# An adaLN block of retention and FFN: first x on two hardware queues, turned rows in a bank of their own, FFN's first product one step later

### What does this kernel compute?

```python
mod = (silu(c) @ wmod).reshape(8, 6, 1, -1)
sa, ca, ga, sb, cb, gb = (mod[:, i] for i in range(6))   # ga, gb: magnitude at least 0.25
h = layernorm(x) * (1 + ca) + sa
x = x + ga * attn(h)
h = layernorm(x) * (1 + cb) + sb
x = x + gb * ffn(h)

def attn(x):      # 16 heads of 64, T = 2048
    q, k, v = x @ W_q.T, x @ W_k.T, x @ W_v.T
    decay = gamma[h] ** (t - s) for t >= s, else 0
    y = ((q k^T) * decay / 8) v
    y = (y - mean) / sqrt(var + eps) * gn_weight + gn_bias   # mean, var of a head over all t
    return y @ W_o.T

def ffn(x):       # 64 units, each with 16 hidden
    s = x @ Win + bin_
    g = sum_h(relu(s[..., None] * W1 + b1) * W2) + b2
    return g @ Wout + bout
```

### Which lines change?

The first x chunks 0 and 1 stay on SyncE's queue, and 2 and 3 go to ScalarE's queue ahead of one table of constants. The q weight is laid out by pieces, and x chunks 4 to 7 stand earlier among its pieces. The first turn follows the first modulation product. Turned rows of chunks 8 to 15 go to the two halves of `psY`, which the mix uses later; norm and turn move by two blocks and one block. In the last loop FFN's first product, its activations and all that follows from them come one step later, and the output is stored seven steps behind and no longer six. `POOL_T` is empty, so what hangs on it does nothing.

```diff
-NORM_AT.update({POS["k", 4 * (g - 2), 0] + 1 + 2 * i: 4 * g + i for g in (2, 3) for i in range(4)})
+NORM_AT.update({POS["k", 4 * (g - 2), 0] - 1 + 2 * i: 4 * g + i for g in (2, 3) for i in range(4)})
...
-HTURN_AT.update({POS["k", 4 * (g - 2), 0] + 3 + 2 * i: (4 * g + i,) for g in (2, 3) for i in range(4)})
+HTURN_AT.update({POS["k", 4 * (g - 2), 0] + 2 + 2 * i: (4 * g + i,) for g in (2, 3) for i in range(4)})
...
-    wq_d = din("wq", [128, 8192])
+    wq_d = din("wq", [8, 128, 1024])
...
     def ps_t(c):
-        if c >= 8:
-            return psM[:].bitcast(BF16)
-        ps = ps_b if c % 4 < 2 else psY
+        ps = ps_b if c < 8 and c % 4 < 2 else psY
         return ps[:].bitcast(BF16)[:, 1024 * (c % 2):1024 * (c % 2 + 1)]
     def ps_o(t):
-        return ps_a[:] if t >= 10 and t % 2 == 0 else psY[:]
+        return ps_a[:] if t >= 9 and t % 2 == 1 else psY[:]
...
# vector
-                if t >= 6:
-                    out_add(t - 6)
+                if t >= 7:
+                    out_add(t - 7)
...
# scalar
             sc.dma_start(kb_sb[:], kb_d[:, :]).then_inc(S["s_kb"], 16)
+            for c in (2, 3):
+                sc.dma_start(xa[c][:], x_d[128 * c:128 * (c + 1), :]).then_inc(S[f"s_x{c}"], 16)
             sc.dma_start(kf_sb[:], kf_d[:, :]).then_inc(S["s_kf"], 16)
...
-                if t >= 4 and t % 2 == 0:
-                    relu(t // 2 - 2, 0, 8)
                 if t >= 5 and t % 2 == 1:
-                    ffn_g((t - 5) // 2)
+                    relu((t - 5) // 2, 0, 8)
+                if t >= 6 and t % 2 == 0:
+                    ffn_g((t - 6) // 2)
                 ln_sd(16 + t)
-                ln2_apply(t)
-            ffn_g(5)
-            relu(6, 0, 4)
+                if t not in POOL_T:
+                    ln2_apply(t)
+            relu(5, 0, 8)
             ln_sd(31)
             turned_2(14)
+            ffn_g(5)
             ln2_apply(15)
-            relu(6, 4, 8)
+            relu(6, 0, 8)
             turned_2(15)
...
# gpsimd
             for j in range(8):
-                g.dma_start(wq[:, 1024 * j:1024 * (j + 1)],
-                            wq_d[:, 1024 * j:1024 * (j + 1)]).then_inc(S[f"s_wq{j}"], 16)
-                if j >= 4:
-                    g.wait_ge(S["a_hn"], j - 3)
-                    g.dma_start(xa[j - 4][:], x_d[128 * j:128 * (j + 1), :]).then_inc(
-                        S[f"s_xq{j - 4}"], 16)
+                g.dma_start(wq[:, 1024 * j:1024 * (j + 1)], wq_d[j, :, :]).then_inc(S[f"s_wq{j}"], 16)
+                for c in {3: (4, 5), 4: (6,), 5: (7,)}.get(j, ()):
+                    g.wait_ge(S["a_hn"], c - 3)
+                    g.dma_start(xa[c - 4][:], x_d[128 * c:128 * (c + 1), :]).then_inc(
+                        S[f"s_xq{c - 4}"], 16)
...
# sync
-            for c in range(4):
-                x_load(c)
+            x_load(0)
+            x_load(1)
...
# tensor
             def turn(c):
                 t.wait_ge(S["a_hn"], c + 1)
                 if 4 <= c < 8:
                     t.wait_ge(S["a_hT"], c - 3)
+                elif c >= 8:
+                    t.wait_ge(S["a_hT"], c - 1)
+                    t.wait_ge(S["a_y"], 4 * (c // 4 - 2))
...
             def mix(c):
+                t.wait_ge(S["a_hT"], 4 * min(g + 3, 4))
...
+            mod(0)
             turn(0)
-            mod(0)
             turn(1)
+            mod(1)
             turn(2)
             turn(3)
-            mod(1)
...
                 for c in HTURN_AT.get(n, ()):
-                    if c >= 8:
-                        psm_free(hs, ks, mods)
                     turn(c)
...
                 out_proj(tt)
-                if tt >= 3 and tt % 2 == 1:
-                    ffn_in((tt - 3) // 2)
-                if tt >= 5 and tt % 2 == 1:
-                    ffn_mid((tt - 5) // 2)
-                if tt >= 6:
-                    ffn_out(tt - 6)
+                if tt >= 6 and tt % 2 == 0:
+                    ffn_mid((tt - 6) // 2)
+                if tt >= 4 and tt % 2 == 0:
+                    ffn_in((tt - 4) // 2)
+                if tt >= 7:
+                    ffn_out(tt - 7)
             turn_2(14)
+            ffn_in(6)
+            ffn_mid(5)
+            ffn_out(9)
+            ffn_in1(14)
             ffn_out(10)
-            ffn_in1(14)
+            ffn_out(11)
             turn_2(15)
             ffn_mid(6)
-            ffn_out(11)
             ffn_in1(15)
+            ffn_out(12)
             ffn_mid1(14)
-            ffn_out(12)
```

More of the change, by code:

```diff
@@ L81 @@
 GN_AT = {POS["v", 4 * g, 0] + 9 + j: (g, j) for g in range(3) for j in range(8)}
+POOL_T = ()
 GN_LAST_AT = {93: (0, 4, 12, 14), 94: (4, 8, 12, 14)}
@@ L228, in build_nc @@
            "t_A", "t_s", "t_g", "t_o", "t_h2",
-           "a_sil", "a_tab", "a_sd", "a_hn", "a_hT", "a_kT", "a_v", "a_y", "a_P", "a_gn", "a_r", "a_g", "a_h2"]
+           "a_sil", "a_tab", "a_sd", "a_hn", "a_hT", "a_kT", "a_v", "a_y", "a_P", "a_gn", "a_r", "a_g", "a_h2", "p_hn"]
     )
@@ L455, in _ @@
                     gn_apply(2 + t // 2)
-            for t in range(10, NCH):
+            for t in range(9, NCH):
                 out_add(t)
@@ L538, in ln2_apply @@
                     sc.wait_ge(S[f"s_h2{(t - 2) % 8}"], 16 * ((t - 2) // 8 + 1))
-                else:
-                    sc.wait_ge(S["t_hT"], 15 + t)
                 sc.activation(hn[t % 2][:], xr(t), AF.Identity, bias=nmr[:, 16 + t:17 + t],
@@ L637, in _, with xr_load @@
             g.dma_start(wo[:], wo_d[:, :]).then_inc(S["s_wo"], 16)
-            for t in range(NCH):
[L639 to L647, removed]
+            def xr_load(t):
+                g.dma_start(xr(t), x_d[128 * t:128 * (t + 1), :]).then_inc(S[f"s_xr{t % 12}"], 16)
+            for t in range(4):
+                g.wait_ge(S["a_hn"], 13 + t)
+                xr_load(t)
+            g.wait_ge(S["t_blk"], 88)
+            for t in range(4, 8):
+                xr_load(t)
+            g.wait_ge(S["t_blk"], 96)
+            for t in range(8, 12):
+                xr_load(t)
+            for t in range(NCH):
+                if t in POOL_T:
+                    g.wait_ge(S["d_seq"], vm[("rho", 16 + t)])
+                    if t >= 2:
+                        g.wait_ge(S[f"s_h2{(t - 2) % 8}"], 16 * ((t - 2) // 8 + 1))
+                    g.tensor_scalar(hn[t % 2][:], xr(t), rho[:, 16 + t:17 + t], nmr[:, 16 + t:17 + t],
+                                    ALU.mult, ALU.add).then_inc(S["p_hn"], 1)
+                if 8 <= t < 12:
+                    g.wait_ge(S[f"s_o{t - 8}"], 16)
+                    xr_load(t + 4)
         @blk.sync
@@ L663, in _ @@
                 x_load(c)
-            for t in range(NCH + 6):
+            for t in range(NCH + 7):
                 if t < NCH - 2:
@@ L670, in _ @@
                         s.wait_ge(S["t_s"], p - 5)
-                    s.wait_ge(S["a_hn"], 16 + t + 1)
+                    if t in POOL_T:
+                        s.wait_ge(S["p_hn"], t + 1)
+                    else:
+                        s.wait_ge(S["a_hn"], 16 + t + 1 - len(POOL_T))
                     s.dma_start_transpose(
@@ L674, in _ @@
                         hn[t % 2][:]).then_inc(S[f"s_h2{t % 8}"], 16)
[L675 to L678, removed]
+                if t >= 7:
+                    s.wait_ge(S["d_seq"], vm[("out", t - 7)])
+                    s.dma_start(out_d[128 * (t - 7):128 * (t - 6), :], xr(t - 7)).then_inc(
+                        S[f"s_o{(t - 7) % 12}"], 16)
             for b in range(12):
@@ L700, in mod, with psm_free @@
                 mm.then_inc(S["t_mod"], 1)
-            def psm_free(hs, ks, mods):
-                t.wait_ge(S["a_hT"], hs)
+            def psm_free(ks, mods):
                 if ks:
@@ L820, in _ @@
             t.wait_ge(S["s_kb"], 16)
+            mod(0)
             turn(0)
-            mod(0)
             turn(1)
+            mod(1)
             turn(2)
             turn(3)
-            mod(1)
             mod(2)
             mod(3)
-            hs, ks, mods = 4, 0, 4
+            ks, mods = 0, 4
             for n in range(NBLK + 1):
@@ L833, in _ @@
                 if n in KTURN_AT:
-                    psm_free(hs, ks, mods)
+                    if n == 66:
+                        t.wait_ge(S["d_seq"], vm["sbw"])
+                    psm_free(ks, mods)
                     turn_k(KTURN_AT[n])
@@ L837, in _ @@
                 for c in HTURN_AT.get(n, ()):
-                    if c >= 8:
-                        psm_free(hs, ks, mods)
                     turn(c)
-                    hs += 1
                 if n in MIX_AT:
@@ L857, in _ @@
                     mm.then_inc(S["t_sbw"], 1)
-                if n == 63:
-                    t.wait_ge(S["d_seq"], vm["sbw"])
             t.wait_ge(S["d_seq"], vm["gs"])
@@ L902, in ffn_out @@
                 t.wait_ge(S["a_g"], tt // 2 + 1 if tt < 14 else tt - 6)
-                if 1 <= tt <= 10:
+                if 1 <= tt <= 9:
                     t.wait_ge(S["d_seq"], vm[("out", tt - 1)])
```

(8 more changed lines are left out.)

### Where does the old version spend its time?

The page is one execution under the profiler, slowest core; times in us unless marked ns, Lnnn a source line. Parts: engine busy times, 40 slices in busy tenths (PEclk is TensorE's granted clock), DMA queues, the critical chain, the costliest instruction groups (busy, mean ns, idle before and its releaser), DMA issues.

```text
span 429.8 us, 7700 instructions; the slowest of 8 cores (421.9 to 429.8 us)
## 1 busy us (share of the span) xinstructions
PE 335.4 (78%) x2778; PEld 171.4 (40%) x2778; DVE 243.5 (57%) x504; ACT 167.3 (39%) x256; POOL 27.0 (6%) x52
## 2 busy tenths in 40 slices
PE   0014956987699996689988999999468789897963
PEld 0013422443355543345433555555323344443441
DVE  1114573464467575435585444694778877575634
ACT  2127364035443105454100244334302576463791
POOL 4015200000000000000002000010100000000000
PEclk9999996999899999999998999999969999897965
DMA  8999999999256550016209600050402225788325
GB/s 164 204 193 176 230 209 204 210 167 188 79 114 120 96 103 1 2 15 133 52 0 192 201 3 2 2 189 10 167 30 48 50 50 132 204 163 213 123 114 229
DMA packets 28085, 51.39 MB, mean 120 GB/s; under 512 B 18255, under 2 KB 18511, under 8 KB 25872
## 3 DMA queue, kind: packets, MB, share of 16 engines
q0 software_dynamic: 8656, 31.86, 37.2%
q1 hardware_dynamic: 19104, 18.64, 15.5%
q10 hardware_dynamic: 288, 0.40, 0.5%
HBM read 60.20 MB, written 8.39 MB: 160 GB/s over the span
## 4 chain that ended last, share of the span: by engine, by line
PE 53%; DVE 15%; DMA 11%; ACT 10%; issue 8%; DVEq 1%; SPq 0%; ACTq 0%
PE ps_a L754 22%; PE ps_a L745 11%; DMA xa<-x 7%; DMA hT<-hn 4%; ACT hn L475 3%; DVE lst L250 3%; PE ps_b L773 3%; PE ps_a L873 2%; DVE lst L251 2%; PE psY L801 2%; PE psY L792 2%; PE psM L722 2%; PE psM L697 2%; ACT qf L552 1%; ACT hn L541 1%
## 5 line engine op out<-in xcount | busy, mean ns | idle before, releaser
L355 DVE TENSOR_TENSOR st<-ps_b,kb_sb 128x512 bf16<-128x512 f32 x64 | 41.2, 686 | 42.4 <-PE ps_b L773 42.3
L745 PE MATMUL ps_a<-hT,wq_sb 128*128 128x512 bf16 x256 | 61.6, 397 | 3.5 <-DVE hT L275 2.8
L754 PE MATMUL ps_a<-wk_sb,hT 128*128 128x512 bf16 x256 | 60.4, 387 | 2.3 <-DVE t1c L381 2.3
L754 PE MATMUL ps_a<-wv_sb,hT 128*128 128x512 bf16 x256 | 61.6, 384 | 0.0
L468 ACT ACTIVATE sd<-mv,epst 128x1 f32<-128x1 f32 x32 | 9.5, 296 | 100.0 <-DVE mv L253 77.3
L344 DVE TENSOR_TENSOR kt<-ps_a,kf_sb 128x512 bf16<-128x512 f32 x32 | 22.1, 690 | 32.5 <-PE ps_a L754 32.4
L745 PEld LDWEIGHTS ps_a<-hT,wq_sb 128*128 128x128 bf16 x256 | 25.1, 100 | 35.5 <-issue 9.8
L335 DVE SCALAR_TENSOR_TENSOR qf<-ps_a,kf_sb,tabq 128x512 bf16<-128x512 f32 x32 | 23.9, 748 | 25.8 <-PE ps_a L745 24.1
L754 PEld LDWEIGHTS ps_a<-wk_sb,hT 128*128 128x128 bf16 x256 | 24.6, 99 | 30.1 <-issue 5.0
L515 ACT CAST vt<-ps_a 128x512 bf16<-128x512 f32 x32 | 18.7, 584 | 42.2 <-PE ps_a L754 42.2
L490 ACT COPY kfm<-psM 128x1024 bf16<-128x1024 bf16 x16 | 16.2, 1010 | 46.5 <-PE psM L722 46.5
(11 more groups left out here) (124 smaller groups left out, 409.6 us busy)
## 6 DMA issues: line engine op xcount, KB each, us to landing
ybf<-wm POOLq DMA_DIRECT2D x12, 1024.0 KB, 12.1
xa<-x SPq DMA_DIRECT2D x12, 512.0 KB, 14.6
xa<-x POOLq DMA_DIRECT2D x12, 512.0 KB, 16.6
out<-xa SPq DMA_DIRECT2D x8, 512.0 KB, 4.6
wq_sb<-wq POOLq DMA_DIRECT2D x8, 256.0 KB, 37.5
wk_sb<-wk POOLq DMA_DIRECT2D x2, 1024.0 KB, 29.6
wv_sb<-wv POOLq DMA_DIRECT2D x2, 1024.0 KB, 43.8
wq_sb<-wo POOLq DMA_DIRECT2D x1, 2048.0 KB, 13.6
```

The costliest lines, as they stand in the source:

```text
L355: done(v.tensor_mul(st[c % 2][:, 1024 * gg + 512 * rnd:1024 * gg + 512 * (rnd + 1)], ps_b[:, 512 * gg:512 * (gg + 1)], mask), ("S", c, rnd))
L745: mm = t.matmul(ps, wq[:, 1024 * h + 128 * dc:1024 * h + 128 * (dc + 1)], hT[c % 3][:, 512 * dc:512 * (dc + 1)], start=(dc == 0), stop=(dc ...
L754: mm = t.matmul(ps, hT[c // 4 % 3][:, 512 * dc + 128 * i:512 * dc + 128 * (i + 1)], w[:, 4096 * h + 512 * dc:4096 * h + 512 * (dc + 1)], s ...
```

### What were the times without the change?

| | before |
|---|---|
| time, median of 3 runs (lowest to highest) | 432.44 us (429.3 to 432.58) |
| profiled execution: time; span of the slowest core | 431.51 us; 429.8 us |
| spans of the 8 cores | 421.9 to 429.8 us |
| busy: PE, PEld, DVE, ACT, POOL | 335.4, 171.4, 243.5, 167.3, 27.0 us |
| chain that ended last | PE 53%, DVE 15%, DMA 11%, ACT 10%, issue 8% |
| granted clock of the slowest core | 0.94 |
| FFN's hidden activation L552, 128x256 | 567 ns each, 56 of them |

### Did it help?

The kernel now needs 5.1% less time.

The changed kernel takes 408.72 us (407.66 to 413.19), the kernel before 432.04 us (429.3 to 432.58); the ratio is 0.9492, 95% interval 0.9411 to 0.9573. The time is that of the slowest core. The spans of the eight cores were 421.9 to 429.8 us before (median 423.6) and are 402.9 to 406.1 us now (median 404.9): the median core gained 18.7 us, the slowest 23.7 us, since it stood 6.2 us above the median before and stands 1.2 us above it now.

The account below looks back on a forecast made before the run. The prediction saw a chain of four stages, each with its own limit, three touched: 2.5 + 4 + 11 + 6 - 3 = 20.5 us, about 18 expected as the full DMA may delay weights; 414 us, range 404 to 425.

Parts of the forecast that it names:

- the largest term: k and v blocks of the first two groups: 11 us taken of 15.9 us TensorE idle time in four stretches.
- the start: Start and q weight order: first projection 2.5 us sooner, and 4 us back in the stretch from 43 to 70 us.
- the FFN: Last loop: one step later saves 6 us of waits for the transposing DMA, 3 us are given back on ScalarE.
- two waits that go: k and v blocks: a second bank and a norm two blocks ahead remove both waits; 11 us.
- The 2.5 us: Start: x on two hardware queues comes earlier, modulation weights later; first projection expected 2 to 3 us sooner.
- The 4 us: Stretch from 43 to 70 us: x rows 4 to 7 queue behind q weight pieces; about 4 of 8.2 us come back.
- 6 in the loop: FFN's first product waits 2.44 and 2.70 us for the transposing DMA; one step later it has landed: 6 us.
- 3 in the tail: Sixth hidden block's 8 activations move behind the last loop step, ahead of ScalarE's last norms: 3 us given back.
- The way to a slower kernel: About 438 us if first projection starts 6 us later, late v weights eat k's gain, ScalarE tail outweighs loop; slower 0.04.

### Why was the prediction right, and which of its terms were wrong?

The change took the kernel from 432.04 to 408.72 us. The prediction said 414 us, between 404 and 425 us, as a sum of four terms. The total holds because the largest term was set about 10 us too low and two others, the start and the FFN, 5 to 6 us too high each; that the errors met was luck.

**The main cause: the rows of the next groups no longer stop TensorE in the k and v blocks.** While group 0's and 1's k and v blocks run, the rows of groups 2 and 3 are normed and turned. Before, TensorE met the turn when the norm had just started, and turned k and turned rows shared one bank, each waiting for ScalarE's copy of the other. The two stretches took 51.5 and 50.3 us on the median of the eight cores and take 41.3 and 39.8 us now: 20.7 us. With these edits alone (and one wait for a bias moved, below) the kernel took 411.99 us, 0.9547 of before, where the whole change has 0.9492. Both halves of the edit count: with the norm early but the bank shared the stretches took 45.2 and 44.1 us and the kernel 417.86 us, with the bank apart but the norm late 48.8 and 47.5 us and 421.7 us. So the prediction's mechanism, two waits that go, was right; neither half alone would have done.

**This term was mis-sized: 11 us forecast, 20.7 us measured.** The trace of before showed 15.9 us of idle time, and the prediction took 11 of them without giving a reason. All but 0.2 us went. Beside that, idle time is not all that a wait costs: on the profiled core TensorE's busy time in the two stretches fell too, from 85.8 to 80.9 us for the same work. A run of eight products that starts afresh takes longer than one that follows another, as the timelines of TensorE show, the first row from before, the second from after:

```profile
94.70 1.89 PE L754 MATMUL ps_a<-wk_sb,hT 128*128 128x512 bf16 x8
```

```profile
94.85 3.62 PE L771 MATMUL ps_a<-wk_sb,hT 128*128 128x512 bf16 x16
```

Sixteen in a row take 3.62 us, so the second eight cost 1.73 us, 0.16 us less than eight by themselves; seven pauses in each stretch make that about 2.2 us. The Trainium skill ("TensorE: Matmul & The Clock Gate", "Step-by-step: what each phase is for") says that a product by itself cannot hide the time in which its results leave the array, while in a stream the next product covers it. The 0.16 us go the same way, but the profile models the ends of products, so this is no independent test. The lower clock is the other part. In the profiled run of before seven of eight cores ran 3.4 to 6.8 us of the first stretch, from 111 us on, at 1.2 GHz (the stretch from 103 to 121 us shows a mean granted clock of 0.91), behind the run of short waits; in the changed kernel no core falls to it between 80 and 285 us. What it costs shows with the bank apart but the norm late: there four cores fell to 1.2 GHz for 3.4 us of the first stretch and took 49.6 us, the four others 48.0 us. Waits alone do not settle it: in the second stretch of before only four of eight cores fell, and with the norm early but the bank shared none, though TensorE waited 3.4 us or more in each stretch.

**The start: 6.5 us forecast (2.5 before the first projection, 4 behind it), 1 to 2 us measured.** Each term failed at the wait that it meant to take off.

The 2.5 us took x for what the first projection waits for. It needs x and four modulation weights, and these were nearly level before: the fourth norm started at 37.1 us and the last of the weights landed at 39.4 us (medians of the cores). Now the norm starts at 28.5 us, but that weight lands at 39.5 us; the first q block is copied at 45.4 us and not 47.1 us, the first k block at 87.7 us and not 88.6 us. The DMA brings no more than before in the first 43 us, 182 GB/s on the median core in both kernels (175 and now 192 GB/s in the first 20 us). TensorE now waits for the weights (5.10 us ahead of the last modulation product):

```profile
34.48 0.99 PE L707 MATMUL psM<-silb,ybf 128*128 128x1 bf16 x32 [3.50 <-DMA ybf<-wm]
40.58 0.99 PE L707 MATMUL psM<-silb,ybf 128*128 128x1 bf16 x32 [5.10 <-DMA ybf<-wm]
43.07 9.13 PE L762 MATMUL ps_a<-hT,wq_sb 128*128 128x512 bf16 x32 [1.50 <-DVE hT L275]
```

The 4 us took the idle time from 43 to 70 us for a wait for x rows 4 to 7 behind pieces of the q weight. The trace of before does not show that wait: on all eight cores those rows had landed 0.2 to 4.2 us before VectorE came to them, and it began each one's statistics without a pause, right behind its copy of a q block. In that kernel, chunk 4:

```profile
52.11 0.75 DVE L335 SCALAR_TENSOR_TENSOR qf<-ps_a,kf_sb,tabq 128x512 bf16<-128x512 f32 x1 [0.97 <-PE ps_a L745]
52.77 0.68 DVE L250 BATCH_NORM_STATS2 lst<-xa 128x6 f32<-128x512 f32 x1
```

TensorE stood for norms that VectorE and ScalarE reach only between q blocks, so rows that land sooner give nothing: the q blocks of groups 0 and 1 take 42.2 us, where they took 41.7 us. In exchange the fifth q block now waits for its piece of the weight:

```profile
53.32 1.89 PE L762 MATMUL ps_a<-hT,wq_sb 128*128 128x512 bf16 x8 [1.12 <-DMA wq_sb<-wq]
```

The new start alone, put into the kernel before, took 427.28 us against 428.96 us. Beside the changed rows it made 411.99 us into 404.81 us, but on the median core 2.2 us there too; the rest is two cores that stood out, for a reason that stays open. The Trainium skill ("DMA: Bandwidth & Descriptors", "Queues, rings and completion order") says that a DMA engine takes packets in turn from the queues that have work, and its "Rules for kernel authors" that spreading transfers over issuing engines raises no bandwidth. This case agrees with the first in the 8.6 us by which the fourth norm comes sooner, and with the second over the first 43 us, 182 GB/s in both kernels.

**The FFN: 3 us gain forecast (6 in the loop less 3 in the tail), a loss of about 3 us measured.** From the first residual sum to the end the median core took 102.3 us and takes 105.2 us; with the loop's old steps put back into the changed kernel it took 102.0 us, and the kernel 404.81 us. In the three kernels with the later step the stage takes 103.5 to 106.2 us on the median core, in the four without it 101.9 to 102.3 us. Two steps of the sum failed. First, the loop's gain was read from the stalls of one core, the slowest, and taken for time. That core waited for the transposing DMA at two places and lost 4.5 us or more at each; on six others only the first of them was long, and on one neither (on the median core the eleventh residual sum followed the tenth by 9.3 us, and does so by 4.8 us now). Most other pairs of steps run at 10 to 10.6 us in both kernels, so the later step gave them nothing, and the steps from the sixth to the eighth sum got 2.9 us longer. From first to last residual sum the median core took 78.6 us and takes 77.1 us: 1.6 us and not 6. The wait that the prediction saw did go, and another took its place. TensorE's waits in the loop and tail on the profiled core (us in total, times, longest), before and then after:

```profile
PE psKV L885 <- DMA hT<-hn: 8.2, 4, 2.7
PE psKV L885 <- ACT qf L552: 3.5, 2, 2.8
PE psM L897 <- ACT qf L552: 1.0, 1, 1.0
```

```profile
PE psM L912 <- ACT qf L552: 6.4, 6, 2.6
PE psKV L900 <- ACT qf L552: 2.0, 1, 2.0
```

No wait for the transposing DMA is left, and the waits for ScalarE's activations went from 4.5 to 8.4 us. Second, the tail grew from 23.5 to 28.2 us, 4.7 us and not 3. Its rows on ScalarE, after and then before:

```profile
377.75 3.74 ACT L552 ACTIVATE qf<-psKV,b1f,sm_sb 128x256 bf16<-128x256 f32 x8
381.35 0.32 ACT L470 ACTIVATE sd<-mv,epst 128x1 f32<-128x1 f32 x1
381.54 1.04 ACT L567 COPY hT<-ps_b 128x1024 bf16<-128x1024 bf16 x1
385.40 0.47 ACT L561 ACTIVATE gT<-psM,sm_sb 64x256 bf16<-64x256 f32 x1 [2.82 <-PE psM L912]
385.77 1.23 ACT L541 ACTIVATE hn<-xa,nmr,rho 128x1024 bf16<-128x1024 f32 x1
386.90 3.72 ACT L552 ACTIVATE qf<-psKV,b1f,sm_sb 128x256 bf16<-128x256 f32 x8
```

```profile
407.43 1.90 ACT L552 ACTIVATE qf<-psKV,b1f,sm_sb 128x256 bf16<-128x256 f32 x4
409.22 0.30 ACT L468 ACTIVATE sd<-mv,epst 128x1 f32<-128x1 f32 x1
409.41 1.01 ACT L567 COPY hT<-ps_b 128x1024 bf16<-128x1024 bf16 x1
410.30 1.26 ACT L541 ACTIVATE hn<-xa,nmr,rho 128x1024 bf16<-128x1024 f32 x1
411.44 1.92 ACT L552 ACTIVATE qf<-psKV,b1f,sm_sb 128x256 bf16<-128x256 f32 x4
```

Before, the last norm (`hn`) follows its root (`sd`) by 1.1 us. Now it follows by 4.4 us: it stands behind a copy of `gT`, which waits 2.82 us for a second FFN product, and that product stands on TensorE behind the next first product, which waited for the sixth block's eight activations. The seventh block's activations then stand in one piece of 3.72 us between the last norm and the copy of the last turned rows, where only half of them stood.

**Not in the prediction: about 2 us in the q blocks of group 3.** The change also moves TensorE's wait for the FFN's folded bias by three blocks, which the diff as printed leaves out. That stage went from 24.2 to 22.2 us, in every kernel that had this edit and in no other. Before, TensorE stood for the bias ahead of the first k block of group 2:

```profile
PE ps_a L754 <- DVE t1c L381: 2.3, 1, 2.3
```

That wait is gone; one of 0.9 us for VectorE's copy of a k block is left there. In the kernel before, five of eight cores fell to 1.2 GHz behind the 2.3 us (24.1 to 24.4 us for the stage), the three others did not (22.9 us). The edit was not run by itself.

**The way to a slower kernel came about in one part of three.** The prediction saw 438 us if three things met. The first projection did not start 6 us later, but a little sooner; the v weights did not hold back the faster k blocks, TensorE has no wait for them in the stretch from 88 to 121 us; but the longer ScalarE tail did cost more than the loop gave, 4.7 against 1.6 us.

### What carries over to other kernels?

When an engine in order meets work that depends on two others, give each hand-over its own buffer and start the producer early enough, and test both: here each alone left 4 to 8 us of the 10 us in place. Before giving a load a better place, ask which one the first product waits for last, and whether any engine waits for this one at all: here x came 8.6 us earlier and the first product followed the last weight, and rows 4 to 7 had no one waiting for them. Look for a stall on all cores before counting it: here the second of the two that were read stood on one core of eight. And moving work one step later moves it into the tail, where its whole chain counts (here 4.7 us).

### What did the runs show of the hardware?

Eight products of 128x512 take 1.89 us after a pause and 1.73 us behind others, so by the profile, which models their ends, a pause of TensorE cost 0.16 us beside its own length in these stretches. Behind repeated waits of 0.6 to 3.0 us the granted clock fell to 1.2 GHz on seven of eight cores in one stretch, on four in the next, and where the waits were gone it did not; 3.4 us at that clock made such a stretch 1.6 us longer (49.6 against 48.0 us on cores of the same execution). With first x on two hardware queues the fourth norm started 8.6 us sooner, and the last of the four modulation weights, on the software queue, landed at 39.5 us, where it had landed at 39.4 us.
